# Two small-head attentions: new stack layout with three buffers, value products between the query and key units, DRAM clearing issued elsewhere

## The diff under test

- Query and key rows are permuted in the weights (`SPREAD`), so that the four heads of a group lie together in a piece; the DRAM pieces are stored by batch. A stack is loaded with 6 DMAs of 24 rows of 8 KB in place of 18 DMAs of 8 rows of four 2 KB parts.
- `as_stack` gets three buffers, and a step starts the load for the step after the next one.
- The three rows of maxima lie at partitions 72 to 74, right behind the terms, where they lay at 96 to 98; fewer partitions are set to constants ahead, and after the cleared values.
- The value products and their copies are made between the query and key units.
- Two tiles of attn3 lie in the norm's scratch tiles.
- The DRAM clearing is issued in `attn0`, behind its weights.

```diff
@@ load_input
-            for r in range(2):
-                sp.dma_start(k.m1_sent[r], k.dram["m1_empty"]).then_inc(k.sem("emptied"), 16)
-                sp.dma_start(k.m1_got[r], k.dram["m1_zero"]).then_inc(k.sem("emptied"), 16)
-            for r in range(2):
-                sp.dma_start(k.m2_sent[r], k.dram["m2_empty"]).then_inc(k.sem("emptied"), 16)
@@ attn0, behind its three loads
+                for r in range(2):
+                    sp.dma_start(k.m1_sent[r], k.dram["m1_empty"]).then_inc(k.sem("emptied"), 16)
+                    sp.dma_start(k.m1_got[r], k.dram["m1_zero"]).then_inc(k.sem("emptied"), 16)
+                for r in range(2):
+                    sp.dma_start(k.m2_sent[r], k.dram["m2_empty"]).then_inc(k.sem("emptied"), 16)
@@ attn_small
-MAXROW = 96
+MAXROW = TERMS * DH
-    KL = 16 * 2 * TERMS
+    KL = 16 * 2 * PIECES
+    STACKS = 3
-        stack = k.sb(ctx, "as_stack", [P, 2, 2, HG, T], BF16)
+        stack = k.sb(ctx, "as_stack", [P, STACKS, 2, HG, T], BF16)
-            later = k.sb(ctx, "as_later", [P, JT, P])
-            clipped = k.sb(ctx, "as_clipped", [P, 2, T])
+            later = k.sq[:].rearrange("p c n -> p (c n)")[:, 0:JT * P].rearrange("p (j m) -> p j m", j=JT)
+            clipped = k.std[:].rearrange("p c n -> p (c n)").rearrange("p (a t) -> p a t", a=2)
-                def load_stack(li, u):
+                def load_stack(li):
+                    u = li % STACKS
                     grp, b = li % GROUPS, li // GROUPS
-                    for term in range(TERMS):
-                        for z, p in ((q_of, term // PIECES), (k_of, term % PIECES)):
-                            view = k.pieces[z][p].rearrange("(q g r) t -> q r g t", q=GROUPS, g=HG)
-                            sp.dma_start(stack[term * DH:(term + 1) * DH, u, z],
-                                         view[ds(grp, 1), :, :, ds(b * T, T)].rearrange("a r g t -> (a r) g t"))\
-                                .then_inc(s("stack_loaded"), 16)
+                    rows = slice(grp * P // GROUPS, (grp + 1) * P // GROUPS)
+                    for a in range(PIECES):
+                        lo = a * PIECES * DH
+                        one = k.pieces[q_of][b, a, rows].rearrange("(r g) t -> r (g t)", g=HG).unsqueeze(0)
+                        sp.dma_start(stack[lo:lo + PIECES * DH, u, q_of].rearrange("p g t -> p (g t)"),
+                                     one.broadcast_to([PIECES, DH, HG * T])).then_inc(s(f"stack_loaded_{li % 2}"), 16)
+                        each = k.pieces[k_of][b, :, rows].rearrange("a (r g) t -> a r (g t)", g=HG)
+                        sp.dma_start(stack[lo:lo + PIECES * DH, u, k_of].rearrange("p g t -> p (g t)"), each)\
+                            .then_inc(s(f"stack_loaded_{li % 2}"), 16)
@@ the DMA queue's step
+                    if li + 2 < STEPS8:
+                        sp.wait_ge(s("mixed"), (li + i0) * JT)
+                        load_stack(li + 2)
                     if not last:
-                        sp.wait_ge(s("mixed"), (li + i0) * JT)
-                        load_stack(li + 1, 1 - u)
-                    if not last:
-                        move_max(li + 1, 1 - u)
+                        move_max(li + 1)
                 store_pieces(0, HALF)
                 sp.wait_ge(s("stack_ready"), rep + 1)
-                load_stack(0, 0)
+                load_stack(0)
+                load_stack(1)
                 store_pieces(HALF, UNITS)
@@ TensorE
                     if n < UNITS:
                         project(n)
+                        for t in range(n * NT // UNITS, (n + 1) * NT // UNITS):
+                            values(t)
@@ ScalarE
                     if n >= 1:
                         split(n - 1)
-                for t in range(NT):
...
+                    if n >= 2 and n % 2 == 0:
+                        copy_values(n // 2 - 1)
@@ GpSimd
-                g_.memset(stack[64:96], 0.0)
-                for u in range(2):
-                    g_.memset(stack[96:128, u, q_of], 0.0)
-                    r = g_.memset(stack[96:128, u, k_of], 1.0)
-                r.then_inc(s("stack_ready"), 1)
-                pool.wait_ge(s("stack_ready"), rep + 1)
                 g_.memset(v_all[:], 0.0).then_inc(s("v_zeroed"), 1)
                 pool.wait_ge(s("v_zeroed"), rep + 1)
                 g_.memset(v_all[:, :, :, :, DH:DH + 1], 1.0).then_inc(s("v_ones"), 1)
+                pool.wait_ge(s("v_ones"), rep + 1)
+                for u in range(STACKS):
+                    r = g_.memset(stack[64:96, u, k_of], 1.0)
+                r.then_inc(s("stack_ready"), 1)
```

More of the change, by code:

```diff
@@ L28 @@
 NEG = -1.0e30
-(IDENT, MEAN, ONES8, TRI, ONES, ROT, MASKN, MASKT, REV, SELH) = range(10)
-NCONST = 10
+(IDENT, MEAN, ONESQ, ONES8, TRI, ONES, ROT, MASKN, MASKT, REV, SELH) = range(11)
+NCONST = 11
 PH, PK, TOPK = 8, 32, 16
@@ L81, in __init__ @@
         self.peer_keys = self.sb(top, "peer_keys", [P, 2 * PH * PK])
-        self.pieces = [nc.dram_tensor(f"pieces_{z}", (3, P, N), BF16, kind="Internal").ap() for z in "qk"]
+        self.pieces = [nc.dram_tensor(f"pieces_{z}", (B, 3, P, T), BF16, kind="Internal").ap() for z in "qk"]
         self.maxima = nc.dram_tensor("maxima", (3, 4 * T), BF16, kind="Internal").ap()
@@ L115, in two_banks @@
         return self.bank[:, b:b + 2, :].rearrange("p b n -> p (b n)")
-KONE, SGN, EPS_LN, EPS_RMS = range(4)
+ROWS, SGN, EPS_LN, EPS_RMS = range(4)
 TILES = CH // P
@@ L801, in store_pieces @@
                         sp.wait_ge(s("pieces"), u0 + n + 1)
-                        sp.dma_start(k.pieces[z][:, :, c * CH:(c + 1) * CH].rearrange("a p t -> p a t"), piece[:, n % 2])\
+                        b, half = divmod(c, NC // B)
+                        sp.dma_start(k.pieces[z][b, :, :, half * CH:(half + 1) * CH].rearrange("a p t -> p a t"), piece[:, n % 2])\
                             .then_inc(s(f"pieces_stored_{n % 2}"), 16)
@@ L805, in store_pieces, with move_max @@
                         sp.wait_ge(s(f"pieces_stored_{par}"), 8 * (u0 + hi))
-                def load_stack(li, u):
+                def load_stack(li):
+                    u = li % STACKS
                     grp, b = li % GROUPS, li // GROUPS
-                    for term in range(TERMS):
-                        for z, p in ((q_of, term // PIECES), (k_of, term % PIECES)):
-                            view = k.pieces[z][p].rearrange("(q g r) t -> q r g t", q=GROUPS, g=HG)
-                            sp.dma_start(stack[term * DH:(term + 1) * DH, u, z],
-                                         view[ds(grp, 1), :, :, ds(b * T, T)].rearrange("a r g t -> (a r) g t"))\
-                                .then_inc(s("stack_loaded"), 16)
-                def move_max(li, u):
+                    rows = slice(grp * P // GROUPS, (grp + 1) * P // GROUPS)
[7 more added lines that the diff above has]
+                            .then_inc(s(f"stack_loaded_{li % 2}"), 16)
+                def move_max(li):
+                    u = li % STACKS
                     sp.wait_ge(s("mpieces"), li + i0 + 1)
@@ L823, in step @@
                 def step(li, u, first=False, last=False):
+                    if li + 2 < STEPS8:
+                        sp.wait_ge(s("mixed"), (li + i0) * JT)
+                        load_stack(li + 2)
                     if not last:
-                        sp.wait_ge(s("mixed"), (li + i0) * JT)
-                        load_stack(li + 1, 1 - u)
-                    if not last:
-                        move_max(li + 1, 1 - u)
+                        move_max(li + 1)
                 store_pieces(0, HALF)
                 sp.wait_ge(s("stack_ready"), rep + 1)
-                load_stack(0, 0)
+                load_stack(0)
+                load_stack(1)
                 store_pieces(HALF, UNITS)
-                move_max(0, 0)
+                move_max(0)
                 drive(step)
@@ L854, in meansq @@
                         pe.wait_ge(s("std"), n - 1)
-                    nc.tensor.matmul(k.bank[:, 2 + n % 2, :], k.c(ONES8), k.sq[:, n % 2, :], start=True, stop=True)\
+                    nc.tensor.matmul(k.bank[:, 2 + n % 2, :], k.c(ONESQ), k.sq[:, n % 2, :], start=True, stop=True)\
                         .then_inc(s("meansq"), 1)
@@ L863, in rotate, with values @@
                         .then_inc(s("rotated"), 1)
+                def values(t):
+                    if t % 4 == 0 and t >= 8:
+                        pe.wait_ge(s("v_copied"), rep * NT + t - 4)
+                    nc.tensor.matmul(k.bank[:, 6 + t // 4 % 2, t % 4 * P:(t % 4 + 1) * P], k.xn[:, t * P:(t + 1) * P],
+                                     w_in[:, 2, :], start=True, stop=True).then_inc(s("v_made"), 1)
                 for n in range(UNITS + 1):
@@ L887, in row_scores @@
                     if n == 0:
-                        pe.wait_ge(s("stack_loaded"), KL * (li + i0) + KL)
+                        pe.wait_ge(s(f"stack_loaded_{li % 2}"), KL * ((li + i0) // 2 + 1))
```

(35 more changed lines are left out.)

## The computation

```python
x = x + 0.5 * ffn0(ln(x)); x = x + attn0(ln(x)); x = x + 0.5 * ffn0(ln(x))
x = x + 0.5 * moe1(ln(x))
x = x + attn1(ln(x))            # 16 heads of 8, q and k RMS-normed and rotated, causal softmax
x = x + 0.5 * moe1(ln(x)); x = x + 0.5 * moe2(ln(x)); x = x + delta(ln(x))
x = x + 0.5 * moe2(ln(x)); x = x + 0.5 * bit(ln(x))
x = x + attn3(ln(x))            # 16 heads of 8, causal, clipped to +-100, smoothed softmax
x = x + 0.5 * bit(ln(x))

# attn1 and attn3, for each batch and head
attn = q @ k.T * 8 ** -0.5      # q, k: (1024, 8)
attn = where(causal, attn, -inf)
out  = softmax(attn) @ v        # attn3: softmax of the clipped scores, eps added, renormed
return concat_heads(out) @ w_proj.T
```

## Where the time went without the edit

| what | value |
|---|---|
| median of 3 runs | 3907.64 us |
| profiled execution: own time, span | 3916.86 us, 3915.1 us |
| PE (TensorE matmul) busy | 2939.1 us, 75% |
| PEld (weight load) busy | 1642.7 us, 42% |
| DVE (VectorE) busy | 2237.4 us, 57% |
| ACT (ScalarE) busy | 1519.8 us, 39% |
| POOL (GpSimd) busy | 848.0 us, 22% |
| mean granted TensorE clock | 0.828 |
| DMA moved | 96.00 MB, mean 25 GB/s |

### Profiler output for the unedited kernel

How to read it: one execution, slowest core, us unless ns; L and a number is a source line. 1 busy time by engine, 2 the same in 40 slices (tenths; PEclk the granted TensorE clock), 3 DMA queues, 4 the chain that set the end, 5 groups by cost and what they waited for, 6 DMA issues and landing times. The chain is left out here.

```text
span 3915.1 us, 43442 instructions
## 1 busy us (share of the span) xinstructions
PE 2939.1 (75%) x15328; PEld 1642.7 (42%) x15328; DVE 2237.4 (57%) x5802; ACT 1519.8 (39%) x2292; POOL 848.0 (22%) x684
## 2 busy tenths in 40 slices
PE   5877798999998777766557577659658857677777
PEld 3777742333332677754222323437225522222223
DVE  4788765666666888824634343124553346565663
ACT  3544454555554654432133234223222223333334
POOL 1566500000000565535000000343014160000000
PEclk7988999999999988888677778779778866676668
DMA  4000000000000000021111110231012121111010
GB/s 145 1 1 1 1 22 1 1 0 1 0 1 12 1 1 1 1 74 39 40 22 16 23 13 14 76 113 43 8 58 59 34 48 21 18 13 13 13 14 17
DMA packets 76361, 96.00 MB, mean 25 GB/s; under 512 B 24318, under 2 KB 59947, under 8 KB 74116
## 3 DMA queue, kind: packets, MB, share of 16 engines
q1 hardware_dynamic: 69044, 81.19, 8.8%
q0 software_dynamic: 7104, 12.05, 1.0%
HBM read 73.44 MB, written 32.35 MB: 27 GB/s over the span
## 5 line engine op out<-in xcount | busy, mean ns | idle before, releaser
L2183 PE MATMUL banks<-sq,pr_e 128*128 128x128 f32 x4096 | 523.8, 296 | 170.8 <-DVE pr_e L2385 170.8
L2183 PEld LDWEIGHTS banks<-sq,pr_e 128*128 128x128 f32 x4096 | 518.8, 212 | 176.9 <-issue 176.9
L2311 POOL TENSOR_TENSOR pr_pair<-pr_sims 128x1024 f32<-128x1024 f32 x256 | 481.0, 1910 | 351.0 <-DVE pr_e L2385 350.3
L891 PE MATMUL banks<-as_stack 72*128 72x512 bf16 (+3 forms) x768 | 289.9, 418 | 309.3 <-DMA as_stack<-pieces_k 206.6
L1197 DVE TENSOR_REDUCE as_mx<-banks 128x1 f32<-128x512 f32 (+3 forms) x512 | 290.2, 586 | 330.5 <-PE banks L894 255.3
L2277 ACT ACTIVATE banks<-pr_pair,pr_shift 128x1024 f32<-128x1024 f32 x256 | 283.3, 1114 | 328.5 <-DVE pr_e L2385 273.7
L578 ACT ACTIVATE a_e<-banks,a_shift,a_length 128x1024 f32<-128x1024 f32 x256 | 294.4, 1200 | 250.3 <-PE banks L450 250.3
L2385 DVE SCALAR_TENSOR_TENSOR pr_e<-pr_pair,pr_best,banks 128x1024 f32<-128x1024 f32 x256 | 317.9, 1272 | 46.6 <-ACT banks L2277 44.5
L1092 ACT ACTIVATE as_e<-as_clipped 128x1024 f32<-128x1024 f32 (+7 forms) x256 | 171.4, 680 | 326.6 <-DVE as_clipped L1262 326.5
L891 PEld LDWEIGHTS banks<-as_stack 72*128 72x128 bf16 x768 | 83.6, 111 | 504.0 <-DVE as_mx L1197 192.6
L1092 ACT ACTIVATE as_e<-banks 128x1024 f32<-128x1024 f32 (+7 forms) x256 | 160.8, 649 | 327.3 <-PE banks L928 326.0
(11 more groups left out here) (372 smaller groups left out, 4779.4 us busy)
## 6 DMA issues: line engine op xcount, KB each, us to landing
as_stack<-pieces_q SPq DMA_DIRECT2D x144, 64.0 KB
as_stack<-pieces_k SPq DMA_DIRECT2D x144, 64.0 KB
m_w<-m_w SPq DMA_DIRECT2D x4, 2048.0 KB
m_back<-m_got SPq DMA_DIRECT2D x24, 256.0 KB, 4.3
m_w<-m_w SPq DMA_DIRECT2D x4, 1504.0 KB
m_sent<-m_empty SPq DMA_DIRECT2D x2, 2535.0 KB, 29.0
m_w<-m_w SPq DMA_DIRECT2D x2, 1664.0 KB
m_sent<-m_empty SPq DMA_DIRECT2D x2, 1560.0 KB, 12.8
```

What stands on the lines that cost most here:

```text
L891: mm = nc.tensor.matmul(k.bank[:, 4 + n % 2, 0:hi - lo], stack[0:TERMS * DH, u, q_of, g, t * P:end], stack[0:TERMS * DH, u, k_of, g, lo:hi ...
L2183: mm = nc.tensor.matmul(k.bank[:, 4 + ec // 4, (ec % 4) * P:(ec % 4 + 1) * P], e[:, u, h, ec * P:(ec + 1) * P], diag[:, u, h, :], start=h ...
L2311: g.tensor_tensor(pair[:, h % RING], a, b, ALU.add).then_inc(s("pairs"), 1)
```

## Timing with the edit

The kernel now needs 4.5% less time.

The changed kernel takes 3735.38 us, the median of 4 runs (3732.14 to 3737.30), beside 3908.61 us of the kernel before (4 runs): a ratio of 0.9552, with a 95% interval of 0.9523 to 0.9581. That is 173 us less. 234 us less had been forecast, and 3735 us lies above the range of 3625 to 3720 us.

The account below looks back on a forecast made before the run. Three stretches were taken as bound by transfers: the start, attn1's steps and attn3's. Gains of 26 + 123 + 75 + 7 - 7 + 10 = 234 us gave 3674 us, range 3625 to 3720 us.

Parts of the forecast that it names:

- the two main causes: Largest terms forecast: stack asked a step earlier, 123 us in attn1 and 75 in attn3; clearing moved from the start, 26 us.
- 10 us shorter by a better clock: Steps of attn1 and attn3: without the gaps TensorE may be granted more clock than 0.64 to 0.74, put at 10 us.
- The clearing at the start: First norm: pr_gamma's load stands behind the DRAM clearing, VectorE idle until 42.6 us; moving the clearing gains about 26 us.
- all 122.9 us would come off the time: Attn1's steps: a third buffer and asking a step earlier remove TensorE's 7 stack waits, 122.9 us, all counted as gain.
- 75 us forecast: Attn3's steps: 75 of the 83.7 us of stack waits gained, as VectorE works through its backlog during the wait.
- 7 us gained by the value copies: Two set-ups: sixteen value copies of 0.28 us leave the tail except for the last four, about 7 us gained.
- 7 us lost to the second stack's load: Set-ups: two stacks load ahead of the last four units' stores; 7 us deducted, with 5 to 10 possible in attn3.
- moving the tiles and the constants changed no wait: Moving the maxima rows, the tiles and the constants changes no wait that the steps show; no term in the sum.

## Afterwards

### Why the prediction was wrong

The direction and the two main causes were right. The step that failed is the price of the eight steps in each attention: TensorE's own work there was taken as fixed, and even as 10 us shorter by a better clock, and it grew by 37 us. The 54 us between the 234 us forecast and the 180 us between the two profiled spans are 36 us in these steps, 18 us in the set-ups and 6 us in other sublayers, less 6 us gained at the start.

**The main cause is that each step's stack is asked for a whole step earlier.** Before, TensorE stood still for 122.9 us in attn1 and 83.7 us in attn3 until the next step's operands had landed. After, these waits are gone, and the steps are 104 and 67 us shorter. With everything else of the change kept, but the stack asked for as late as before, the waits were back at 110.4 and 60.6 us, the steps took 118 and 53 us more than in the changed kernel, and the kernel took 3897.9 us, beside 3922.8 us of the kernel before. The new form of the load, six transfers of 24 long rows for eighteen of 8 shorter ones, is therefore not the main cause.

**The clearing at the start: right, and 6 us too small.** Some 26 us were forecast for a first norm that no longer waits behind the clearing of DRAM; attn1 starts 31.8 us sooner. With the clearing alone put back the first parameter landed at 42.48 us in place of 14.98, attn1 started 31 us later than in the changed kernel, and the kernel took 3765.9 us, beside 3922.8 us before. The forecast counted from the end of the mean's matmuls at 16.5 us, but the norm now starts at 15.17 us, beside them (42.80 us before). Some 3 us more come from TensorE, which no longer stands still for 27.7 us ahead of the norm: the norm's 32 matmuls behind that wait took 6.99 us before and 3.73 us after.

**The steps of attn1: the failed step is that all 122.9 us would come off the time, and that a clock without gaps would give 10 us more in the two attentions.** The waits did go whole, and TensorE's other idle time in these steps stayed at 51.0 us before and 49.5 after, yet the steps gave only 104 us. TensorE's busy time in them rose from 336.3 to 356.3 us for the same number of matmuls, 20 us, which makes the shortfall of 18.5 us. The granted clock still falls to 0.5, the lower of its two levels (1.2 GHz), in most steps. The one step that ran at 0.92 took 43.7 us, its neighbours at 0.77 took 51.

Taking the waits away is not what made the matmuls longer. In the kernel that asks for the stack as late as before, with 110.4 us of waits, TensorE was busy for 364.8 us in these steps, more than in either of the others. Outside these waits the mean granted clock was 0.83 before, 0.75 in that kernel and 0.78 in the changed one; over whole executions it was 0.817 to 0.819 in all five of that kernel, beside 0.821 to 0.829 in eight of the kernel before. Even the last step, which never waited for a stack, took 44.8 us at a clock of 0.92 before, 50.7 us at 0.76 in that kernel and 50.9 us at 0.77 in the changed one. So the rise goes with the rest of the change, and which part of it lowers the clock stays open. The matmuls of the scores read 75 partitions in place of 99, for one, and no run put that back alone.

Nor is TensorE's wait of 1 to 2 us for the maxima rows at a step's edge needed for the clock to fall: with that wait taken away it fell some 8 us behind the edge, and the step that ran at 0.92 had a wait of 1.07 us. Five kernels with these steps in the same order, the changed one among them, took 395.9 to 409.9 us for them with TensorE busy for 353 to 365 us, so 14 us of this stretch differ from program to program.

**The steps of attn3: 75 us forecast, 67.3 measured.** Here too the transfer waits went whole, and TensorE's busy time rose, from 444.5 to 461.1 us; the clock in the first seven steps was 0.61 to 0.72 before and 0.60 to 0.70 after. The forecast allowed 9 us for work of VectorE that had filled the wait. That is not what was lost, and that the allowance lay in the right direction is luck: apart from the stack waits TensorE was idle for 97.3 us before and 97.0 us after, of which 44.5 and 44.9 us were waits for VectorE's maxima. With the stack asked for late, and 60.6 us of waits, TensorE's busy time was already 457.9 us.

**The set-ups: a sum of zero was forecast, 7 us gained by the value copies less 7 us lost to the second stack's load; 18.3 us were lost.** In attn3 the copies gave about 4.5 us. But ScalarE's wait for a store behind the loads grew by 13.8 us, from 15.43 to 29.27 us, where 5 to 10 had been allowed: by estimate, six transfers of 192 KB take some 15 us at the 80 GB/s seen. With the second load issued behind the stores the wait was 14.89 us, attn3's set-up fell from 114.1 to 99.6 us and attn1's by 3.1 us, and the kernel took 3716.2 us, beside 3922.8 us before. Loading in transfers of eight rows, at nearly three times the share of the DMA engines, left the wait at 33.6 us.

That a transfer of 24 rows read as 3 times 8 is carried by three engines agrees with the Trainium skill, "DMA: Bandwidth & Descriptors", section "Why a DMA increments its semaphore by 16 and not by 1", by which the number of engines is the largest one up to 16 that divides the outermost sizes of both sides; the share of 0.18 to 0.19 here is three sixteenths, and 0.53 with eight rows is about eight of sixteen.

Another 7 us of attn3's set-up had not been seen at all: the prediction said that moving the tiles and the constants changed no wait. The selection tile, formerly written by two memsets, is now written by a tensor_scalar, and GpSimd clears the values at the same moment. The tensor_scalar took 6.96 us beside a clearing of 6.93 us and held the norm behind it. With that one instruction put behind the norm, the set-up fell from 114.1 to 106.9 us and the kernel took 3724.0 us beside 3915.3 us before. The Trainium skill, "SBUF — State Buffer", section "Who interferes with whom", says that of a VectorE tensor_scalar in a mode with two ports and a GpSimd instruction the one that issues first blocks the other for its whole length, while a VectorE instruction with at most one input in SBUF, outside these modes, does not contend. The trace agrees: the tensor_scalar was issued 0.05 us behind the clearing and ended with it, and the norm's subtraction, with one input in PSUM, ran beside the clearing at 0.69 us. In which mode the tensor_scalar ran, no run shows.

The remaining 6 us lie in the sublayers between and behind. The 678.1 us between the two attentions were 673.5 to 676.6 us in the six other kernels, so at least 1.5 us of its 3.5 us is scatter.

### What to carry to other kernels

A wait for a transfer that ends every step is best removed by asking earlier, with one more buffer; here a load that was little faster, and took about 16 us of each step of attn1 when asked for late, left no wait once it had a step of 44 to 54 us to hide in. Do not take an engine's own work as fixed when a change also alters its instructions: 123 us of waiting went whole and gave 104, as TensorE's matmuls took 20 us longer at a lower granted clock. When loads move forward on a queue, look at which stores they now stand in front of, and at what runs on GpSimd when a VectorE write is given another form.

### What was not expected of the hardware

- A tensor_scalar of 128x128 f32 to bf16 took 6.96 us beside a 6.93 us memset of GpSimd, and 3.37 us beside one of 3.5 us; with the tensor_scalar put behind the norm, tensor_tensors of 128x512 ran beside the longer memset at 0.69 us, also one with both inputs in SBUF.
- The rate of the stack's load differs much less than its share of the DMA engines: in the steps of attn1 59 to 66 GB/s at a DMA share of 0.53 to 0.56 (eight rows of four parts), 74 to 82 at 0.18 to 0.19 (24 long rows), 49 to 66 at 0.42 to 0.53 (eight long rows). What limits it is open.
- TensorE's granted clock fell in most steps with TensorE idle for only 1 to 2 us ahead of it, and also with no such wait at the step's edge; in one step it stayed up behind a wait of 1.07 us.
- With the stack asked for as late as before, TensorE was busy 28 us longer in attn1's steps than in the kernel before, with the same number of matmuls and a wait of similar length in each step. Why its clock is lower there is open.
